# A recommendation tower on one core: nine tables by products instead of six or seven, ids spread by DMA, unpadded features, whole interaction products stored and picked apart by DMA

### What does this kernel compute?

```
e = stack([tbl_t[ids[:, t]] for t in 0..25], axis=1)          # 2048 x 26 x 128
f = concat([dense[:, None, :], e], axis=1)                     # 2048 x 27 x 128
g = einsum('bfd,bgd->bfg', f, f)[:, iu, ju]                    # 351 pairs f < g
h = concat([dense, g, dense], axis=1)                          # 2048 x 607
h = maximum(h @ W_top1 + b_top1, 0)                            # 512
h = maximum(h @ W_top2 + b_top2, 0)                            # 256
y = h @ W_top3                                                 # 2048 x 1
```

### Which lines change?

Nine tables, among them two of 1250 rows, are now looked up by products in every chunk, in 44 steps of slices of 125 rows; 17 tables are gathered per tile. The ids of a unit are copied to 125 partitions by one DMA from HBM, as integers. The turned features have 27 slots instead of 32, in a ring of three tiles. A gram is 108 x 108; one engine evicts a whole bank of four of them, ScalarE the even banks and VectorE the odd ones. Four DMAs store the diagonal blocks of half a tile, and 15 DMAs read a chunk's pairs back in runs of 16 samples. The order is one unrolled plan that all engines follow; the layers of the last two chunks are no longer put together at the end.

```diff
-HOT_TABLES = 7
-ODD_ONLY = 1
+VP = 125
+SLOTS = 3
+UNITS = [(5, 6), (10, 11), (12, 13), (16, 17), (20,)]
+GROUPS = [(0, 1, 1, 4), (4, 2, 4, 2), (15, 2, 4, 2), (22, 1, 1, 4), (10, 2, 16, 1)]
+EARLY_STEPS, LATE_STEPS = 6, 8
...
+    for c in range(CHUNKS):
+        if c == 0:
+            plan += spread(hot_items(0, 0, 36), turns(0)) + hot_items(0, 36, STEPS)
+            plan += spread(grams(0), [("w1", k) for k in slices] + [("none",)] * 4)
+        else:
+            last = hot_items(c, STEPS - LATE_STEPS, STEPS)
+            plan += spread(turns(2 * c)[:-1], last) + turns(2 * c)[-1:]
+            plan += grams(2 * c)[:-1] + [("split", c - 1)] + grams(2 * c)[-1:]
+        early = hot_items(c + 1, 0, EARLY_STEPS) if c + 1 < CHUNKS else []
+        plan += spread(mlp(c - 1), early) if c else early
+        fill = hot_items(c + 1, EARLY_STEPS, STEPS - LATE_STEPS) if c + 1 < CHUNKS else []
+        half = len(fill) // 2
+        plan += spread(turns(2 * c + 1), fill[:half])
+        plan += spread(grams(2 * c + 1), fill[half:])
+    plan += [("split", CHUNKS - 1)] + mlp(CHUNKS - 1)
...
-        turned = sb("turned", [P, 2, CHUNK, QUAD], F32)
-        ids_f = sb("ids_f", [P, B + CHUNK], F16)
-        ids_all = sb("ids_all", [P, 3, PAIRED, CHUNK], F16)
-        gram = sb("gram", [P, 2, FM, CHUNK // 4], F32)
+        x = sb("x", [P, SLOTS, P, F], F32)
+        ids_b = sb("ids_b", [P, IDS_BUFS, 2, CHUNK], I32)
+        cells = sb("cells", [P, 2, FOUR, HALF_I], F32)
...
+            def load_ids(n):
...
+                sp.dma_start(ids_b[0:VP, n % IDS_BUFS, 0:many, :],
+                             ids_t[t:t + many, c * CHUNK:(c + 1) * CHUNK].partition_broadcast(VP)).then_inc(
+                                 ids_up[n % IDS_BUFS], 16)
...
+            def store_cells(t, half):
...
+                for s in range(4):
+                    mine = slice(F * s, F * (s + 1))
+                    sp.dma_start(to[(t % TILES * 2 + half) * 4 + s],
+                                 cells[mine, half, mine, :].rearrange("f g i -> f (g i)")).then_inc(stored[half], 16)
+
+            def read_pairs(c):
+                if c:
+                    sp.wait_ge(x_ready, c)
+                for half in range(2):
+                    sp.wait_ge(stored[half], 64 * TILES * (c + 1))
+                of = cells_of(c).rearrange("(k e i) -> e k i", k=BLOCKS, i=HALF_I)
+                for k, at, cell, n in lines:
+                    sp.dma_start(pairs[at:at + n, k, :].rearrange("r (k i) -> r k i", k=BLOCKS),
+                                 of[cell:cell + (n - 1) * (F + 1) + 1:F + 1, :, :]).then_inc(pairs_up, 16)
...
-                    last = nc.tensor.matmul(ps_gram[kb % 2][:, i * 4 * FM:(i + 1) * 4 * FM],
-                                            four.rearrange("d b f -> d (b f)"), four[:, :, 1:F],
+                    four = x[:, slot(t), at:at + 4, :].rearrange("d b f -> d (b f)")
+                    last = nc.tensor.matmul(ps_gram[kb % 2][0:FOUR, i * FOUR:(i + 1) * FOUR], four, four,
...
-                for j in ACT_QUADS:
-                    last = nc.scalar.activation(gram_dst(par, tl, kb, j), gram_src(kb, j), ACT.Copy)
-                last.then_inc(gram_out_a, 1)
+                copy(gram_to(t, kb), gram_from(kb)).then_inc(gram_out_a, 1)
...
+            def split_input(c):
+                if c:
+                    act.wait_ge(mlp_ready, MLP_GROUPS * (c - 1) + M1)
+                for tl in range(TILES):
+                    copy(dense_to(x_hi, tl), dense_of(TILES * c + tl))
+                act.wait_ge(pairs_up, 16 * len(lines) * (c + 1))
+                copy(x_hi[0:KR, 0:KP, :], pairs[0:KR, :, :]).then_inc(x_hi_ready, 1)
```

More of the change, by code:

```diff
@@ L32, with group_features, pair_lines @@
 QUAD = 32
-ROWS_QUAD = P // 4
-PAIRED = 2
+VP = 125
+SLOTS = 3
 OH_BUFS = 4
-SPREAD_AT = 3
 HOT_AHEAD = 3
-HOT_TABLES = 7
-ODD_ONLY = 1
[L43 to L77, removed]
+IDS_BUFS = 3
+UNITS = [(5, 6), (10, 11), (12, 13), (16, 17), (20,)]
+GROUPS = [(0, 1, 1, 4), (4, 2, 4, 2), (15, 2, 4, 2), (22, 1, 1, 4), (10, 2, 16, 1)]
+EARLY_STEPS, LATE_STEPS = 6, 8
+def group_features(group):
+    first, runs, step, run = group
+    return [first + r * step + n for r in range(runs) for n in range(run)]
+def pair_lines(features, rows):
+    step, half = features + 1, features // 2
+    lines, n = [], 0
+    per_slice = (rows - half) // (features - 1)
+    rest = [(half, 0), (half, half), (half + 1, 0)]
+    for k in range(len(rest)):
+        at = 0
+        for d in range(1 + k * per_slice, 1 + (k + 1) * per_slice):
+            lines.append((k, at, d, features - 1))
+            at += features - 1
+        d, first = rest[k]
+        lines.append((k, at, d + first * step, half))
+        assert at + half == rows
     return lines
 def pair_list(sparse, rows):
-    return [tuple(sorted((m + 1 if d else 0, (m + d) % sparse + 1)))
-            for d, s, n in pair_lines(sparse, rows) for m in range(s, s + n)]
+    features = sparse + 1
+    return [tuple(sorted(divmod(cell + m * (features + 1), features)))
+            for k, at, cell, n in pair_lines(features, rows) for m in range(n)]
 def build(nc, dense, ids, ids_t, tables, W1, b1, W2, b2, W3, scratch, out):
@@ L92, in build @@
     CHUNKS = B // CHUNK
+    NT = B // P
     KP = -(-NPAIR // P)
-    KR = -(-NPAIR // KP)
+    KR = NPAIR // KP
     KD = KP
     M1, M2 = HID1 // P, HID2 // P
[L97 to L106, removed]
@@ L114, in build @@
-    UNITS = [len(units[par]) for par in range(2)]
-    STEPS = [UNITS[par] * CK for par in range(2)]
-    assert max(UNITS) <= 4 and all(steps % OH_BUFS == 0 for steps in STEPS)
-    GB = 4
[L118 to L129, removed]
@@ L130, in build @@
-    NREAD = len(reads)
-    places = [("turn", q) for q in range(NGRP)] + [("gram", kb) for kb in range(GBANKS)]
-    chunk_places = [(tl, place) for tl in range(TILES) for place in places]
+    assert D == P and W1.shape[0] == D + NPAIR + D and KP * KR == NPAIR and F % 2 == 1
+    hot = [t for unit in UNITS for t in unit]
+    steps_of = {t: tables[t].shape[0] // VP for t in hot}
+    assert all(steps_of[t] * VP == tables[t].shape[0] for t in hot)
+    UNIT_STEPS = [max(steps_of[t] for t in unit) for unit in UNITS]
@@ new lines, in build @@
+    STEPS, NU = sum(UNIT_STEPS), len(UNITS)
+    turned = [f for group in GROUPS for f in group_features(group)]
+    assert sorted(turned + [t + 1 for t in hot]) == list(range(F)) and turned[0] == 0
+    row_slot = {f: n for n, f in enumerate(turned)}
+    NGRP = len(GROUPS)
+    FOUR = 4 * F
+    GB = 4
+    GBANKS = P // (4 * GB)
+    HALF_I = P // 8
+    CELLS = F * F
+    BLOCKS = 4 * 2 * TILES
+    lines = pair_lines(F, KR)
+    hot_steps = [(c, u, s) for c in range(CHUNKS) for u in range(NU) for s in range(UNIT_STEPS[u])]
@@ L139, in build, with turns, grams, mlp @@
+    def turns(t):
+        return [("turn", t, q) for q in range(NGRP)]
+    def grams(t):
+        return [("gram", t, kb) for kb in range(GBANKS)]
     slices = [KD] + list(range(KP))
[L140 to L142 removed]
+    def mlp(c):
+        return ([("mlp", c, 1, m, k) for m in range(M1) for k in slices]
+                + [("mlp", c, 2, m, k) for m in range(M2) for k in range(M1)]
+                + [("mlp", c, 3, 0, k) for k in range(M2)])
@@ L162, in build @@
[L162 to L189, removed]
+    plan = []
+    for c in range(CHUNKS):
[12 more added lines that the diff above has]
+        plan += spread(grams(2 * c + 1), fill[half:])
@@ L259, in build @@
-        ids_ready = sem("ids_ready")
-        stage_up = [sem(f"stage_up{n}") for n in range(STAGES)]
+        const_ready = sem("const_ready")
+        row_no_ready = sem("row_no_ready")
+        idx_in = [sem(f"idx_in{n}") for n in range(3)]
+        dense_up = [sem(f"dense_up{n}") for n in range(2)]
+        gathers = [[sem(f"gathers{n}_{q}") for q in range(NGRP)] for n in range(2)]
+        ids_up = [sem(f"ids_up{n}") for n in range(IDS_BUFS)]
+        table_up = [sem(f"table_up{t}") for t in hot]
@@ L398, in read_pairs, with slot, table_view, turned_to @@
-        def read_pairs(eng, c, read, done):
-            cell, step, n, k, row = read
-            src = scratch[c][:, cell:cell + (n - 1) * step + 1:step, :].rearrange("j g i -> g j i")
-            dst = pairs[row:row + n, k, :].rearrange("r (j i) -> r j i", j=4)
-            eng.dma_start(dst, src).then_inc(done, 16)
+        def slot(t):
+            return t % SLOTS
+        def table_view(ap, t):
+            return ap.rearrange("p (c d) -> p c d", c=steps_of[t])
+        def turned_to(t, q):
+            first, runs, step, run = GROUPS[q]
+            to = x[:, slot(t), :, :]
+            if runs == 1:
+                return to[:, :, first:first + run]
+            if run == 1:
+                return to[:, :, first:first + (runs - 1) * step + 1:step]
+            return to[:, :, first:first + runs * step].rearrange("d b (r n) -> d b r n", n=step)[:, :, :, 0:run]
@@ L439, in load_w1 @@
-            def load_w1(k):
```

(195 more changed lines are left out.)

613 lines of the change are left out of this document (176 added, 437 removed).

### What does the profiler show before the change?

One profiled execution on the slowest core, in us unless ns is written; L12 is line 12 of the kernel. 1 busy time (PEld: TensorE's weight loads), 2 busy tenths in 40 slices (PEclk: granted clock), 3 DMA queues, 4 the chain that ended last, 5 costly groups with the idle time before them and its releaser, 6 DMA issues.

```text
span 446.7 us, 8765 instructions
## 1 busy us (share of the span) xinstructions
PE 372.9 (83%) x2782; PEld 346.6 (78%) x2782; DVE 225.5 (50%) x522; ACT 257.7 (58%) x528; POOL 316.1 (71%) x332
## 2 busy tenths in 40 slices
PE   0475888998998799897997799896998799665997
PEld 0465787888988799796987799796988799564976
DVE  4565585765445735474444735473345734244510
ACT  2133777768556755766565655775456665534532
POOL 7777777777777777777777777777777777774020
PEclk9986999999999989999998999998799999968899
DMA  5564213342234221531243111531234121521030
GB/s 120 157 197 140 68 50 115 121 131 56 61 103 144 59 58 53 173 84 47 60 159 92 53 54 53 175 81 47 60 114 136 53 57 51 184 65 41 18 127 2
DMA packets 32579, 40.42 MB, mean 90 GB/s; under 512 B 21377, under 2 KB 23958, under 8 KB 32532
## 3 DMA queue, kind: packets, MB, share of 16 engines
q0 software_dynamic: 10144, 20.59, 16.6%
q1 hardware_dynamic: 22414, 19.57, 13.7%
HBM read 30.15 MB, written 9.97 MB: 90 GB/s over the span
## 4 chain that ended last, share of the span: by engine, by line
POOL 60%; issue 20%; PE 10%; DMA 6%; ACT 1%; DVE 1%; SPq 1%; POOLq 0%
POOL rows L505 60%; DMA gram<-in_tbl 5%; PE ps_hot L542 3%; PE ps_gram L629 2%; PE ps_mlp L567 2%; PE ps_mlp L572 2%; PE ps_turn L597 1%; DMA rows<-in_tbl,idx 1%; PE ps_mlp L577 1%; PE ps_turn L567 0%; ACT tab_hi L770 0%; SPq L408 0%; DVE onehot L797 0%; ACT h L713 0%; DVE tab_lo L863 0%
## 5 line engine op out<-in xcount | busy, mean ns | idle before, releaser
L505 POOL DMA_INDIRECT rows<-in_tbl,idx x312 | 309.8, 993 | 95.0 <-issue 94.7
L542 PE MATMUL ps_hot<-onehot,tab_hi 125*128 125x256 f32 x416 | 131.5, 336 | 34.5 <-DVE onehot L797 25.4
L696 ACT ACTIVATE gram<-ps_gram 32x104 f32<-32x104 f32 x256 | 88.1, 344 | 101.3 <-PE ps_gram L629 99.3
L629 PE MATMUL ps_gram<-turned 128*128 128x104 f32 x1024 | 139.3, 282 | 8.7 <-ACT turned L662 7.5
L629 PEld LDWEIGHTS ps_gram<-turned 128*128 128x128 f32 x1024 | 132.7, 200 | 13.7 <-issue 9.0
L797 DVE TENSOR_SCALAR onehot<-ids_all,row_no 125x512 fp32r<-125x512 f16 (+1 forms) x224 | 105.8, 489 | 72.8 <-PE ps_hot L542 68.6
L807 DVE COPY gram<-ps_gram 32x104 f32<-32x104 f32 x256 | 87.3, 341 | 88.9 <-PE ps_gram L629 85.3
L542 PEld LDWEIGHTS ps_hot<-onehot,tab_hi 125*128 125x128 f32 x416 | 84.6, 203 | 38.6 <-DVE tab_lo L863 20.6
L542 PE MATMUL ps_hot<-onehot,tab_lo 125*128 125x256 f32 x416 | 114.0, 294 | 0.0
L662 ACT ACTIVATE turned<-ps_turn 128x256 f32<-128x256 f32 (+2 forms) x105 | 85.0, 856 | 19.8 <-PE ps_turn L597 18.9
L542 PEld LDWEIGHTS ps_hot<-onehot,tab_lo 125*128 125x128 f32 x416 | 84.7, 204 | 0.0
(11 more groups left out here) (53 smaller groups left out, 162.0 us busy)
## 6 DMA issues: line engine op xcount, KB each, us to landing
gram_scratch<-gram SPq DMA_DIRECT2D x8, 832.0 KB, 3.6
rows<-in_tbl,idx POOLq DMA_INDIRECT x312, 2.5
gram<-in_tbl SPq DMA_DIRECT2D x7, 500.0 KB
gram_scratch<-gram SPq DMA_DIRECT2D x8, 384.0 KB
pairs<-gram_scratch SPq DMA_DIRECT2D x92, 26.0 KB
dense_in<-in_r_dense_output SPq DMA_DIRECT2D x16, 64.0 KB
h<-in_W_top SPq DMA_DIRECT2D x2, 256.0 KB, 9.6
w<-in_W_top SPq DMA_DIRECT2D x1, 512.0 KB, 3.7
```

The lines of the kernel that those rows point to most:

```text
L505: pool.indirect_dma_start(rows[:, tt % 2, n, :], None, tables[t], bass.IndirectOffsetOnAxis(ap=idx[:, tt, t:t + 1], axis=0)).then_inc(gath ...
L542: last = nc.tensor.matmul(ps_hot[:, n, :], tab[0:VP, u * PAIRED + n, step, :], onehot[0:VP, s % OH_BUFS, n, :], start=(step == 0 and part ...
L629: last = nc.tensor.matmul(ps_gram[kb % 2][:, i * 4 * FM:(i + 1) * 4 * FM], four.rearrange("d b f -> d (b f)"), four[:, :, 1:F], start=True ...
L696: last = nc.scalar.activation(gram_dst(par, tl, kb, j), gram_src(kb, j), ACT.Copy)
```

### How fast was the old version?

| what | value |
|---|---|
| profiled execution | 448.6 us, span 446.7 us |
| TensorE busy | 372.9 us (83%), 90.0 of 100 us from 200 to 300 us, 19.4 us in the first 45 us |
| GpSimd busy | 316.1 us (71%) |
| ScalarE busy | 257.7 us (58%) |
| VectorE busy | 225.5 us (50%) |
| DMA | 40.42 MB in 32,579 packets |
| chain that ended last | gathers 60%, issue 20%, TensorE 10%, DMA 6% |

### What happened to the run time?

New time over old: 1.1018, so slower.

The changed kernel takes 493.5 us (median of 4 runs, 491.58 to 496.0) against 447.99 us before: 1.1018 times, 95% interval 1.0949 to 1.1087. The profiled execution has a span of 491.6 us against 446.7.

What follows compares the result with a forecast made beforehand. The prediction took TensorE as the limit: 419 us of work, plus 14 at the start and 25 at the end, gave 458 us; 27 us lost in the middle made 485 us, range 452 to 525.

Steps and rivals of the forecast that it cites:

- At the start some 14 us pass without products: Start of the kernel: TensorE has no products for some 14 us while tables load, added to the total.
- TensorE is the limit now, 52 us per chunk: Whole kernel: TensorE work becomes 373 + 46 = 419 us, 52 us per chunk, above the old 50.6.
- lookup products: TensorE: from 832 to 1216 products, adding 46 us at 0.12 us each and 11 us for more steps.
- transposes and id products: TensorE: the 54 id products and 40 transposes go, saving about 11 us.
- interaction products: TensorE: their number stays, and 27 against 26 columns hardly change them.
- The 144 more steps: TensorE lookups: 144 more table steps, each costing 0.08 us extra behind its first product, 11 us.
- The 27 us for the middle: Middle: 3 to 4 us lost per chunk at the in-order split of the pairs and the tile joins, 27 us.
- The GpSimd floor falls to 353 us, 44 us per chunk: GpSimd: 272 gathers remain at 1.30 us each, a floor of 353 us or 44 us per chunk.
- The rival, faster near 420 us: Whole kernel: ends near 420 us if consecutive lookup steps and pair reads are quick; faster by over 1% had chance 0.13.
- their 15 us: Middle: the pair reads have about 15 us, a turn and seven banks, before the in-order split holds ScalarE.
- The end was put at 25 us with nothing under the pair reads: End: pair reads in 64 B pieces, four times as many on one queue, take 25 us with no layers to fill them.
- whole-product evictions buy nothing: Evictions: they unload ScalarE and VectorE, which ended no long wait, so no gain was counted.

### Why was the prediction right in its direction and time, and wrong in some of its terms?

The forecast was slower, 485 us in 452 to 525; measured were 493.5 us against 447.99.

**The main cause is the start.** Of the 44.9 us between the two profiled spans, 30.2 pass before the first interaction product, which starts at 83.2 us and not at 53.0. TensorE cannot begin a lookup before its table and the ids are in SBUF, and the first chunk now needs nine tables, in pieces of 512 B, where it needed six in pieces of 4 KB. Two runs show both parts. With the tables loaded in 4 or 5 KB pieces alone, the first interaction product came 11.9 us earlier and the kernel took 480.83 us. With two of the nine tables gathered again, the pieces still small, it came 15.3 us earlier and the kernel took 466.35 us. The two were not run together, so their sum, 27.2 of 30.2 us, is not a measured one.

Moving the other loads of the start to a second queue changed little (last table split at 69.34 us, 69.50 without; 491.07 us). What was not tried is another place for the ids of the fourth unit of tables: they come behind all nine tables, and 5.9 us of TensorE's last long wait at the start, which ends at 72.80 us, are for them alone.

The start also counts for more than before. In the kernel before, GpSimd set the pace and worked through it: it was busy 41.7 of the first 53 us. Now TensorE sets the pace, and a late start of TensorE is not made up later: GpSimd, which is ahead, waits 46.6 us for it.

**"At the start some 14 us pass without products" was mis-sized.** It counts a wait for the first tables, as if the rest came while TensorE works. TensorE is busy 30.3 of the first 83.2 us, so 53 us pass without products, against 27 of 53.0 us before. The term had to be the landing of the last table and of the ids loaded among and behind the tables, some 5 us per 500 KB of tables, and not the wait for the first.

**"TensorE is the limit now, 52 us per chunk": the limit was right, what fills it was not.** The period is 51.2 us. With the products of the low table halves left out, the kernel took 462.88 us; the period was 45.3 and 44.0 us in two early chunks and 49.3 in the last four, where GpSimd stopped it. But TensorE is busy 393 us in all and not 419. Some 4 us of each 51.2 us are no work: 2.65 us wait for the split pairs, and then come 3.5 us at a granted clock of 0.55, close to the 1.2 GHz level, where products start 0.21 us apart and not 0.12. With the next tile's turn moved into that wait and nothing else changed, the period was 48.4 us and the kernel took 473.18 us. The Trainium skill's page "TensorE: Matmul & The Clock Gate" has this clock, 1.2 GHz cold and 2.4 GHz warm, in "Part 1: The HAM clock gate"; the trace agrees with both levels.

The 26 us between 419 and 393 come from three terms. They show when each product is counted from its start to the start of the next, at most to its own end.

| TensorE work | before | after | difference | forecast |
|---|---|---|---|---|
| lookup products | 129 us | 167 us | +38 | +57 |
| transposes and id products | 41 us | 29 us | -12 | -11 |
| interaction products | 117 us | 102 us | -15 | about 0 |
| layers | 86 us | 95 us | +9 | 0 |

The lookups were priced with 0.20 us between the first two starts of every step, but in a row of steps only the first has it. (The 144 more steps are also 128: 352 one-hot writes against 224.) That the interaction products hardly change was wrong: one takes 262 ns in the mean and not 282, and its weight load 174 and not 200; why was not tried by itself. The layers grew as their first products run at the lower clock.

**The 27 us for the middle came out at 379.0 - 349.6 = 29.4 us, for another reason.** The pairs were not late: before the last chunk ScalarE waited only 0.4 us for them. TensorE's 19.3 us before the layers are the time in which ScalarE and VectorE split the pairs; the rest lies mostly at the joins of tiles, as forecast.

**"The GpSimd floor falls to 353 us, 44 us per chunk" failed.** It took the gather of the kernel before, 1.30 us with its issue. The gathers were 40 fewer but slower: 1055 ns instead of 993, and 1159 ns with the low halves left out, when TensorE held GpSimd back less. With 0.30 us between two of them, 34 of these make a floor of about 49.5 us per chunk, hardly below the old 50.6. That is where the expected gain of fewer gathers would have gone even on a faster TensorE. The cause is VectorE's one-hot writes, 352 instead of 224: with the low halves still left out, these writes cut to 32 of 256 columns and every DMA left in place, the gathers fell from 1159 to 969 ns and the period of the late chunks from 49.3 to about 46.3 us.

The Trainium skill's page "SBUF — State Buffer", section "Who interferes with whom", says that VectorE in a mode with two ports locks GpSimd out of the port pair that they share, and that `tensor_scalar` can enter such a mode. This agrees with the run. It also fits the durations, though they do not prove the mode: a one-hot write takes 506 ns in the mean for 512 columns and 393 for 256, 113 ns for 256 more, while a subtraction with two inputs takes 1493 ns for 1280 columns and 1224 for 1024, 269 ns for 256 more.

**The rival, faster near 420 us, did not come.** It wanted steps that follow each other to cost clearly less than 0.5 us, and the pairs to land within their 15 us. The first did not hold: such a step takes 0.48 us. The second did, in all chunks but the last. Neither would have saved the 30.2 us of the start.

**The end was put at 25 us with nothing under the pair reads; it is smaller.** ScalarE waits 11.5 us for the last pairs, and TensorE is idle for about 16 us of the last 29.5. Against the kernel before the end costs 4.8 us, partly as the layers after that wait again start 0.21 us apart.

So the total came out near the forecast because errors cancelled, and that is luck: idle time at the start that was 39 us too short was set off by TensorE work that was 26 us and an end that was 9 us too long: 53 + 393 + 29 + 16 = 491 us.

That whole-product evictions buy nothing was not tried by itself. ScalarE's busy time fell from 257.7 to 164.3 us, and in the middle it ended no wait of TensorE longer than 2.6 us before or 1.3 us after.

### What carries over to other kernels?

When a table moves from gathers into SBUF, price its load before the first product by the landing of the last byte that this product's stage needs, ids included, at the rate at which the trace shows such loads landing, and not by the first wait. When work moves from one engine to another that is 90% busy, look for the floor of both: here nine tables (51.2 us per chunk on TensorE) and seven (49.8 on GpSimd) lay within 1.4 us per chunk, so the costs at the start weighed most. A short wait in front of a row of products costs more than its length if the clock falls in it; put other products there.

### What did the runs show of the hardware beyond the forecast?

- Loads of 500 KB landed 5.2 and 5.5 us apart at the end of the row in pieces of 512 B, and 4.4 to 4.7 us apart in 4 KB pieces; over all nine tables and what lay between them that was 11 us.
- A gather on GpSimd takes 0.94 us undisturbed and 1.6 us in the mean (12.62 / 8) while VectorE writes one-hot columns almost without pause. Twice the DMA share beside it left it at 0.93 us (12.12 / 13).
- A second queue for 1 MB of small loads made the first table land 10 us later and the last no earlier.
